# Attention scores in two halves with a bank each, and a new order and new offsets for all engines, in a language model layer with experts

### What is the reference?

```python
h = take(weight * (mask_u < 0.9) / 0.9, words, axis=0)      # [32, 128, 128]
h = h + attn(layernorm(h))
h = h + ffn(layernorm(h))

def attn(x):              # 8 query heads, 2 key/value heads, head width 64 (32 plain + 32 rotary)
    c_q, c_kv = rms(x @ W_DQ, q_ln_w), rms(x @ W_DKV, kv_ln_w)
    q = rms(concat(c_q @ W_UQ, rope(c_q @ W_QR)), q_head_norm_w)
    k = rms(concat(c_kv @ W_UK, rope(x @ W_KR)), k_head_norm_w)
    v = c_kv @ W_UV
    w = softmax(causal(q @ k.T / 8))
    return (w @ v + (x @ W_VR)) @ W_O

def ffn(x):               # 8 experts, the best 2 for each token, hidden width 512
    h = layernorm_affine(x, ln_g, ln_b)
    vals, idx = top_k(h @ w_r.T + b_r, 2)
    y = gelu(h @ W1[e] + b1[e]) @ W2[e] + b2[e]             # for every expert e
    return x + sum_k softmax(vals)[k] * y[idx[k]]
```

### Which lines change?

The scores, the row maximum, its scaling and the exponentials are split in two halves of four heads, with one bank of `sc` for each, so the scores of one half wait only for the exponentials of the same half of the tile before. The eight exponentials, before in groups of 3, 3 and 2, are now 2, 2, 3 and 1, and the last one runs in the next step. The offsets in `AT` and the order of the instructions on TensorE, ScalarE, VectorE and GpSimd are new; the instructions themselves are the same otherwise, and VectorE has one reduction and one small multiplication more per tile. In the expert stage VectorE packs the numbers of four blocks into one word, reads a word for every four blocks and takes each number by a shift and a mask; the number of blocks planned first falls from 33 to 32. In the prep, the transposes of the value and output weights move ahead of the first step, VectorE's constants move ahead of it as well, and the folds that hung in the steps stand between them. The list below is cut; left out are the moves of whole stages within `step`.

```diff
-PREP_SCALED, PREP_LATENT, PREP_ROUTER, PREP_ROWS, PREP_CENTRE, PREP_TURNED, PREP_WOR, PREP_ALL = 3, 5, 9, 13, 15, 17, 18, 19
+PREP_SCALED, PREP_LATENT, PREP_ROUTER, PREP_ROWS, PREP_TURNED, PREP_CENTRE, PREP_WOR, PREP_ALL = 3, 5, 9, 13, 15, 17, 18, 19
 
 
 AT = {
-    "xnT_ps": 0, "proj_q": 1, "proj": 1, "qT_ps": 2, "kT_ps": 2, "scores": 3, "pT_half_ps": 4, "pT_ps": 4, "oT_ps": 4,
-    "attn": 4, "rank_ps": 8,
-    "norm_exp": 0, "xn": 1, "squares": 2, "squares_q": 2, "qT": 2, "kT": 3, "exp0": 3, "exp3": 3, "exp6": 3, "pT_half": 4,
-    "pT": 4, "oT": 4,
-    "keep": 0, "ln1_stats": 0, "ln1_mv": 0, "ln1_x": 0, "norm_n1": 0, "norm_n2": 0, "norm_rs": 0, "keep_rs": 0, "shift": 0,
-    "xnT": 0, "v": 1, "rope_b": 2, "kv_x": 2, "rope_a": 2, "k_squares": 2, "q_squares": 2, "kv_inv": 2, "k_x": 2, "q_x": 2,
-    "head_x": 2, "logit_x": 2, "row_max": 2, "neg_max": 2, "inv_half": 3, "inv_sum": 3, "logit_in": 4, "h1": 4,
-    "ln2_stats": 4, "ln2_mv": 5, "ln2_x": 5, "logits": 5, "top": 6, "top_idx": 6, "pick": 6, "both": 6, "hn": 6, "rank": 8,
-    "slot": 8, "slot_f": 9,
-    "rope": 2, "k_norm": 3, "probn": 4, "probn_half": 4, "list": 10,
+    "xnT_ps": 0, "proj": 1, "proj_q": 1, "qT_ps": 2, "kT_ps": 2, "scores_a": 3, "scores_b": 3, "pT_half_ps": 4, "pT_ps": 4,
+    "oT_ps": 4, "attn": 4, "rank_ps": 6,
+    "norm_exp": 0, "xn": 0, "squares": 1, "squares_q": 1, "kT": 2, "qT": 2, "exp0": 3, "exp2": 3, "exp4": 3, "exp7": 4,
+    "pT_half": 4, "pT": 4, "oT": 4,
+    "ln1_stats": 0, "keep": 0, "ln1_mv": 0, "ln1_x": 0, "norm_n1": 0, "norm_n2": 0, "norm_rs": 0, "keep_rs": 0, "shift": 0,
+    "xnT": 1, "v": 1, "kv_x": 1, "k_squares": 1, "k_x": 1, "q_squares": 1, "q_x": 1, "logit_x": 1, "rope_a": 1, "rope_b": 2,
+    "kv_inv": 2, "head_x": 2, "row_max_a": 3, "row_max_b": 3, "neg_max_a": 3, "neg_max_b": 3, "inv_half": 3, "inv_sum": 4,
+    "h1": 5, "ln2_stats": 5, "logit_in": 5, "ln2_mv": 5, "ln2_x": 5, "logits": 5, "top": 6, "top_idx": 6, "hn": 6, "pick": 6,
+    "both": 6, "rank": 7, "slot": 7, "slot_f": 7,
+    "rope": 2, "k_norm": 2, "probn_half": 3, "probn": 4, "list": 8,
 }
 G_HEAD, G_LN2 = 2, 5
 LATE_LN2 = 29
@@ -96,7 +96,7 @@
     def at_most(tiles):
         return (2 * P * tiles + E * (P - 1)) // P
 
-    NA = -(-(2 * P * CUTS[0] - E * (P - 1)) // P)
...
-    NA = -(-(2 * P * CUTS[0] - E * (P - 1)) // P)
+    NA = -(-(2 * P * CUTS[0] - E * (P - 1)) // P) // UNROLL * UNROLL
...
-        block_ef = sb("block_ef", [P, NB])
+        block_ef = sb("block_ef", [P, -(-NB // UNROLL) * UNROLL])
+        four_e = sb("four_e", [1, -(-NB // UNROLL)], I32)
+        four_w = sb("four_w", [1, UNROLL])
+        four_x = sb("four_x", [1, NB - NA + UNROLL])
+        four_f = sb("four_f", [1, -(-NB // UNROLL)])
...
+            def score_heads(g, b):
+                r = slice(g * HD, (g + 1) * HD)
+                pe.matmul(sc[:, g * 512:(g + 1) * 512], ident_b[:], causal[:], start=True, stop=False, skip_group_check=True)
+                for c in range(G):
+                    at = g * 512 + c * P
+                    last = pe.matmul(sc[:, at:at + P], qT[r, b, c, :], kT[r, b, :], start=False, stop=(c == G - 1),
+                                     skip_group_check=True)
+                last.then_inc(s["scores"], 1)
...
-                if active(st, AT["scores"]):
-                    i, b = st - AT["scores"], (u - AT["scores"]) % 2
+                if active(st, AT["scores_a"]):
+                    i = st - AT["scores_a"]
                     pe.wait_ge(s["qT"], i + 1)
                     pe.wait_ge(s["kT"], i + 1)
-                    upto(pe, "probs", st - AT["scores"])
-                    for g in range(KVH):
-                        pe.matmul(sc[:, g * 512:(g + 1) * 512], ident_b[:], causal[:], start=True, stop=False, skip_group_check=True)
-                    for c in range(G):
-                        for g in range(KVH):
-                            r = slice(g * HD, (g + 1) * HD)
-                            at = g * 512 + c * P
-                            last = pe.matmul(sc[:, at:at + P], qT[r, b, c, :], kT[r, b, :], start=False, stop=(c == G - 1),
-                                             skip_group_check=True)
-                    last.then_inc(s["scores"], 1)
-                at_scores(st)
+                    upto(pe, "probs_half", i)
+                    score_heads(0, (u - AT["scores_a"]) % 2)
                 if active(st, AT["pT_half_ps"]):
...
+                if active(st, AT["scores_b"]):
+                    i = st - AT["scores_b"]
+                    pe.wait_ge(s["qT"], i + 1)
+                    pe.wait_ge(s["kT"], i + 1)
+                    upto(pe, "probs", i)
+                    score_heads(1, (u - AT["scores_b"]) % 2)
...
+            turn_values()
             step(0, 0)
             pe.wait_ge(s["cols_in"], 64)
             pe.wait_ge(s["prep_v"], PREP_ROUTER)
             step(1, 1)
             centre_router()
-            turn_values()
+            fold_router()
             step(2, 2)
-            pe.wait_ge(s["prep_v"], PREP_CENTRE)
+            fold_residual()
             pe.wait_ge(s["consts"], 2)
             step(3, 3)
             pe.wait_ge(s["prep_v"], PREP_ALL)
-            for st in range(4, STEPS):
+            for st in range(4, STEPS + 1):
                 step(st, st % U)
-            step(STEPS, STEPS % U)
-            turn_block(1)
-            hide_block(1)
-            step(STEPS + 1, (STEPS + 1) % U)
             for t in range(4, STEPS_C):
                 if t == RANK_LAST:
                     rank_group(NT - 1, pt[:, 512:512 + E * (U + 2)])
...
+            def exp_heads(i, b, heads_of):
+                for h in heads_of:
+                    last = act.activation(prob[:, b, h * P:(h + 1) * P], sc[:, h * P:(h + 1) * P], ACT.Exp,
+                                          bias=nmax[:, b, h:h + 1], scale=rs[:, i + G_HEAD, place(h):place(h) + 1],
+                                          accum_out=lsum[:, b, h:h + 1])
+                return last
...
+                if active(st, AT["exp7"]):
+                    i, b = st - AT["exp7"], (u - AT["exp7"]) % 2
+                    exp_heads(i, b, range(7, 8)).then_inc(s["probs"], 1)
...
+                if active(st, AT["exp0"]):
+                    i, b = st - AT["exp0"], (u - AT["exp0"]) % 2
+                    act.wait_ge(s["neg_max"], 2 * i + 1)
+                    reused(act, "probn_half", i)
+                    exp_heads(i, b, range(0, 2))
...
+                if active(st, AT["exp4"]):
+                    i, b = st - AT["exp4"], (u - AT["exp4"]) % 2
+                    act.wait_ge(s["neg_max"], 2 * i + 2)
+                    reused(act, "probn", i)
+                    exp_heads(i, b, range(4, 7))
...
+            def pack(lo, hi):
+                x = four_x[0:1, 0:(hi - lo) * U].rearrange("p (g k) -> p g k", k=U)
+                link(dve.tensor_tensor(x, block_ef[0:1, lo * U:hi * U].rearrange("p (g k) -> p g k", k=U),
+                                       four_w[0:1, :].unsqueeze(1).to_broadcast([1, hi - lo, U]), ALU.mult))
+                link(dve.tensor_reduce(four_f[0:1, lo:hi], x, AX.X, ALU.add))
+                dve.tensor_copy(four_e[0:1, lo:hi], four_f[0:1, lo:hi])
 
...
+            def max_heads(b, g):
+                dve.tensor_reduce(rmax[:, b, g * G:(g + 1) * G], sc[:, g * 512:(g + 1) * 512].rearrange("p (h k) -> p h k", k=P),
+                                  AX.X, ALU.max, negate=True).then_inc(s["row_max"], 1)
+
+            def scale_max(i, b, g):
+                dve.tensor_tensor(nmax[:, b, g * G:(g + 1) * G], rmax[:, b, g * G:(g + 1) * G], rs[:, i + G_HEAD, g:H:KVH],
+                                  ALU.mult).then_inc(s["neg_max"], 1)
 
...
-                if active(st, AT["row_max"]):
-                    i, b = st - AT["row_max"], (u - AT["row_max"]) % 2
-                    dve.wait_ge(s["scores"], i + 1)
-                    dve.tensor_reduce(rmax[:, b, :], sc[:].rearrange("p (h k) -> p h k", k=P), AX.X, ALU.max,
-                                      negate=True).then_inc(s["row_max"], 1)
...
-                if active(st, AT["neg_max"]):
-                    i, b = st - AT["neg_max"], (u - AT["neg_max"]) % 2
-                    dve.wait_ge(s["row_max"], i + 1)
-                    dve.wait_ge(s["norm_rs"], i + G_HEAD + 1)
-                    reused(dve, "probs", i)
-                    by_group = lambda ap: ap.rearrange("p (g c) -> p g c", g=KVH)
-                    dve.tensor_tensor(by_group(nmax[:, b, :]), by_group(rmax[:, b, :]),
-                                      rs[:, i + G_HEAD, 0:H].rearrange("p (c g) -> p g c", g=KVH),
-                                      ALU.mult).then_inc(s["neg_max"], 1)
...
+                if active(st, AT["neg_max_b"]):
+                    i, b = st - AT["neg_max_b"], (u - AT["neg_max_b"]) % 2
+                    dve.wait_ge(s["row_max"], 2 * i + 2)
+                    dve.wait_ge(s["norm_rs"], i + G_HEAD + 1)
```

(160 more changed lines are left out.)

350 lines of the change are left out of this document (160 added, 190 removed).

### What does the profiler show before the change?

How to read it: one execution, slowest core, us unless ns; L and a number is a source line. 1 busy time by engine, 2 the same in 40 slices (tenths; PEclk the granted TensorE clock), 3 DMA queues, 4 the chain that set the end, 5 groups by cost and what they waited for, 6 DMA issues and landing times.

```text
span 516.5 us, 12653 instructions
## 1 busy us (share of the span) xinstructions
PE 413.2 (80%) x2888; PEld 306.3 (59%) x2888; DVE 353.0 (68%) x1661; ACT 369.5 (72%) x1324; POOL 304.5 (59%) x345
## 2 busy tenths in 40 slices
PE   3767787788788787788788678679797989998892
PEld 1353554554454454455455345459796979998781
DVE  3665787777877876877877877735745455567675
ACT  1337788788788887887887868677564758776662
POOL 6635667567567567577566457746756654644342
PEclk9959999999999999999999989989998999999997
DMA  4000094000000000000000000212222232235555
GB/s 98 21 6 11 12 307 119 11 10 13 12 13 11 12 12 17 23 23 22 22 27 18 21 16 28 57 28 65 78 63 66 82 94 75 78 112 162 156 138 160
DMA packets 35447, 29.64 MB, mean 57 GB/s; under 512 B 9336, under 2 KB 30656, under 8 KB 35376
## 3 DMA queue, kind: packets, MB, share of 16 engines
q1 hardware_dynamic: 26384, 17.12, 12.7%
q0 software_dynamic: 6368, 11.04, 6.9%
q10 hardware_dynamic: 2624, 0.68, 0.6%
HBM read 16.81 MB, written 12.01 MB: 56 GB/s over the span
## 4 chain that ended last, share of the span: by engine, by line
PE 40%; DVE 22%; issue 17%; ACT 11%; POOL 3%; DMA 2%; DVEq 2%; SPq 2%; ACTq 0%; POOLq 0%
PE pj L665 9%; PE sc L702 7%; PE qo L686 4%; PE sc L686 4%; DVE qh L1183 4%; PE pj L763 3%; PE sc L697 3%; ACT prob L939 2%; ACT kT_b L874 2%; PE pj L737 2%; PE ms L773 2%; ACT prob L920 2%; DVE rope_bb L1169 2%; PE ms L653 1%; ACT xn_b L868 1%
## 5 line engine op out<-in xcount | busy, mean ns | idle before, releaser
L481 POOL DMA_INDIRECT slots_y<-ysb,y_idx x71 | 70.1, 988 | 67.8 <-DVE ysb L1462 51.6
L846 ACT ACTIVATE hid_b<-pj,ws 128x128 f32<-128x128 f32 x284 | 81.2, 369 | 34.9 <-PE pj L665 34.8
L665 PE MATMUL pj<-xsT_b,ws 128*128 128x128 f32 x568 | 79.3, 284 | 5.1 <-ACT xsT_b L837 2.3
L438 POOL TENSOR_TENSOR qh<-qh,rope_bb 128x320 f32<-128x320 f32 x32 | 27.4, 856 | 86.0 <-DVE qh L1183 86.0
L665 PEld LDWEIGHTS pj<-xsT_b,ws 128*128 128x128 f32 x568 | 71.1, 197 | 8.0 <-issue 5.1
L1446 DVE COPY ws<-w1x 128x644 f32 x71 | 37.6, 532 | 53.3 <-ACT hid_b L846 30.0
L399 POOL DMA_INDIRECT listed_x<-hn_all,pos_all x64 | 63.8, 996 | 15.1 <-issue 13.9
L1357 DVE TENSOR_REDUCE rmax<-sc 128x8 f32<-128x1024 f32 x32 | 39.2, 1225 | 37.9 <-PE sc L702 36.7
L728 PE MATMUL pt<-pT_b,vt 128*64 128x512 f32 x128 | 34.5, 611 | 29.8 <-ACT pT_b L894 29.8
L894 ACT ACTIVATE pT_b<-pt,rs_all 128x512 f32<-128x512 f32 x32 | 22.0, 687 | 47.5 <-PE pt L711 47.5
L837 ACT ACTIVATE xsT_b<-ms,b_col,g_col 128x128 f32<-128x128 f32 x71 | 33.4, 471 | 19.1 <-PE ms L653 18.9
(11 more groups left out here) (242 smaller groups left out, 1074.1 us busy)
## 6 DMA issues: line engine op xcount, KB each, us to landing
xs<-listed_x SPq DMA_DIRECT2D x71, 65.0 KB, 2.0
y<-slots_y SPq DMA_DIRECT2D x31, 128.0 KB, 2.4
w1x<-in_L_ffn_W SPq DMA_DIRECT2D x1, 2048.0 KB
out<-res_all SPq DMA_DIRECT2D x26, 64.0 KB
slots_y<-ysb,y_idx POOLq DMA_INDIRECT x71, 2.6
listed_x<-hn_all,pos_all POOLq DMA_INDIRECT x64, 2.3
listed_x<-spare SPq DMA_DIRECT2D x15, 65.0 KB
res_all<-in_L_tok_weight,words_T POOLq DMA_INDIRECT x32, 2.5
```

The lines of the kernel that those rows point to most:

```text
L481: pool.indirect_dma_start(slots_y, bass.IndirectOffsetOnAxis(ap=y_idx[:, n % OR:n % OR + 1], axis=0), ysb[:, n % OR, :], None).then_inc(y_ ...
L665: last = pe.matmul(pj[:, b * 512 + c * P:b * 512 + (c + 1) * P], ws[:, n % WR, c * P:(c + 1) * P], xsT[:, b, :], start=True, stop=True)
L846: last = act.activation(hid[:, b, c, :], pj[:, b * 512 + c * P:b * 512 + (c + 1) * P], ACT.Gelu, bias=ws[:, w, C_B1 + c:C_B1 + c + 1])
```

### How fast was the old version?

| what | value |
|---|---|
| median of 3 runs | 520.39 us |
| the profiled execution's own time | 518.23 us |
| its span in the profile | 516.5 us |
| TensorE busy | 413.2 us (80%) |
| ScalarE busy | 369.5 us (72%) |
| VectorE busy | 353.0 us (68%) |
| GpSimd busy | 304.5 us (59%) |
| mean granted TensorE clock | 0.967 |

### Faster or slower?

The edit saved 7.1% of the run time.

The changed kernel takes 480.58 us (median, 476.98 to 481.55), the kernel before 517.38 us over all its runs: a ratio of 0.9293, with a 95% interval of 0.9209 to 0.9377. The profiled execution took 481.55 us, its span is 478.7 us.

What follows compares the result with a forecast made beforehand. The prediction took a ring of waits through ScalarE, TensorE and VectorE to bound the attention step, with no engine full. From 520.4 us, 24 us saved in about 30 steps gave 496, taken as 498 us, range 483 to 518.

Steps and rivals of the forecast that it cites:

- The saving in the attention steps: Attention pipeline: step from 9.83 to about 9.0 us, 0.8 us saved in about 30 steps, 24 us in all.
- the ring: Attention step of 9.83 us: set by waits from last exponential through transposed keys to all scores, with no engine full.
- its cure: Attention scores in halves: next scores start while the other half's exponentials run, attacking ScalarE's 1.48 + 0.27 us idle.
- the sum: Attention cost count: a second reduction and small multiplication on VectorE, about 0.27 us a step; no added TensorE work.
- half of the idle time: Attention step: the new order gives back this share, reaching about 9.0 us, above floors of VectorE 8.0 and ScalarE 8.2.
- The expert stage: Expert products, TensorE nearly full: time should hardly change, as packed numbers spare VectorE register reads it can afford.
- The prep: Moved work at the kernel's start: could give or cost about 2 us; nothing counted.
- The new ring through projection, copy, squares and norm: Attention, rival: shorter offsets make hops between engines set 10.2 us a step, 531 us; slower by over 2% given 0.10.

### Why was the prediction right in direction and too low in size?

The main cause of the measured gain is that the halves and the new order work together in the attention pipeline: 24.5 of the 37.8 us between the two profiled executions. The changed kernel takes 480.6 us; with its order but whole scores it took 547.4 us, and the old order with the halves alone took 546.9 us, both slower than the kernel before (517.4 us, and 515.8 beside these two runs). The second cause is the expert stage, 12.2 us shorter, and about 10 us of that are the packed expert numbers: with four register reads in a row put back the changed kernel took 491.4 us, and its expert stage 163.1 instead of 152.8.

**The saving in the attention steps: right in size.** I forecast a step of 9.0 us and 24 us saved. From the fifth tile to the last the step went from 9.70 to 8.79 us on average, 24.5 us in 27 steps. Near 210 us, where I had read the step, it went further, from 9.83 to 8.48 us.

**What sets the old step: the ring right, its cure wrong in part.** A ring is a closed series of waits through several engines, which each step has to run through. I wrote that after the last exponential ScalarE goes on to the transposed keys, and that TensorE waits for those before it makes all the scores; but I put the cure down to the halves, by which the next scores start while exponentials of the other half still run. With the halves alone the kernel took 546.9 us, 6% more. The old ring ran through ScalarE's order, and only the new order opens it. The chain of waits of the kernel before shows it (start, length, instruction):

```profile
202.62 0.63 ACT prob L939 x3
203.25 0.38 ACT qT_b L948
203.62 0.49 ACT xn_b L868
204.11 0.33 ACT kT_b L874
204.45 0.14 issue
204.58 0.30 PE ms L773
204.88 0.43 PE sc L697 x2
205.31 1.12 PE sc L702 x16
```

The queries, the next input and the keys of the next scores were evicted after all eight exponentials, so no bank that came free earlier could be used. The new order evicts keys and queries ahead of the last four exponentials. The chain of waits of the kernel after, over one step:

```profile
210.87 0.21 PE sc L704
211.09 1.09 PE sc L707 x8
212.17 0.59 PE pt L723 x4
212.76 0.77 PE pj L732 x2
213.53 0.86 PE pj L738 x2
214.39 0.44 PE pt L745 x4
214.82 0.21 PE sc L704
215.04 1.08 PE sc L707 x8
216.12 1.01 PE pt L761 x4
217.13 0.59 PE qo L770 x4
217.72 0.11 PE ms L777
217.83 1.19 PE pt L786 x8
219.02 0.23 PE pt L787 x2
219.25 0.11 PE ms L793
```

All of it is TensorE, 8.49 us with no gap: the first half's scores (219.58 us in the next step) run under the last four exponentials (which start from 218.78 to 220.09 us), and the second half's are no longer waited for. The order in its turn needs the halves: without them ScalarE stood idle 2.45 + 0.32 us in a step, and the step took 10.87 us.

**The price on TensorE: missing from the sum.** I counted 0.27 us a step more for VectorE and nothing for TensorE. The scores of a half use one group of heads, whose products have 64 rows, one half of the array's 128; two such groups no longer alternate, and by the chains above 16 products take 1.09 + 1.08 us, not 1.12 (the timeline, where neighbours overlap, has 1.16 for each group of eight and for the sixteen). With the old order and only the halves added, the step grew by 1.02 us. The Trainium skill's page "TensorE: Matmul & The Clock Gate", section "Part 3: Packing small matmuls — row/col tiling", says that small products at different tile positions run concurrently in the array. The trace agrees, with 1.12 us for sixteen that alternate against 1.09 for eight that don't, but the groups that alternate also write different banks of `sc`, and no run here parts the two. TensorE's busy time in a step rose by less than the 1.05 us of the scores, from 7.93 us (40.34 of 50 us at 9.83 a step) to 8.48; why it rose by less wasn't traced. ScalarE has 7.83 us of work in that step and VectorE 7.91, so TensorE became the first limit. With 0.43 us of its work a step left out (the causal mask) the kernel took 473.2 us and the step fell by 0.22 us, not more, with the other two engines 95% busy at that point. That the sum for the attention part came out right is therefore partly luck: I gave half of the idle time back without saying what would keep the rest, and the new step is set by work of TensorE for which the sum had nothing.

**The expert stage: the step that failed.** I wrote that it "should hardly change: the packed numbers spare VectorE register reads it can afford", and the range from 483 to 518 us missed by 2.4 us at its lower end for that reason: the stage became 12.2 us shorter (165.0 to 152.8), and without them the kernel would have taken about 493 us. With 12 us more on top of the forecast gain of 22 my sum gives 486; of the 6 us that are left, 3 are the kernel before itself, which took 517.4 us in the comparison and not the 520.4 that I started from. VectorE was busy only 58% of the stage (95.84 of 165.0 us), but it read four registers in a row. In the chain of waits of the kernel before, the end of one of four:

```profile
360.51 0.30 DVEq L1443
...
360.84 0.18 DVEq L1443
...
361.06 0.02 DVEq L1443
...
361.31 0.74 DVE ws L1446
```

A read takes 0.6 us with its gaps, so four hold VectorE for about 2.4 us while the biases, the outputs and the next weights wait. The packed numbers alone on the kernel before took 505.9 us against 515.7. One read ahead of each block, unpacked, took 478.8 us, as good as the packed word. The row that should have warned me stood on the page of before:

```profile
L1446 DVE COPY ws<-w1x 128x644 f32 x71 | 37.6, 532 | 53.3 <-ACT hid_b L846 30.0
```

VectorE was idle 53.3 us ahead of its 71 weight copies; in the changed kernel it still is for 29.8 us.

The four reads don't cost the same everywhere. Time in us from the first product on the rows of one block (the transpose into `ms`) to that of a later one:

| blocks | before | changed | changed, four reads in a row | before, packed numbers |
|---|---|---|---|---|
| 0 to 4 | 17.8 | 14.2 | 18.1 | 14.9 |
| 4 to 24 | 50.1 | 39.1 | 42.5 | 44.3 |
| 24 to 36 | 25.9 | 30.8 | 31.1 | 25.8 |
| 36 to 52 | 30.7 | 30.6 | 30.8 | 30.6 |
| 52 to 64 | 28.0 | 25.7 | 28.8 | 26.3 |

In the steady middle, from block 36 to 52, the reads cost nothing that can be seen. The loss lies in the first blocks, up to the 24th and behind the 52nd. A part of it is the clock: with the four reads put back the granted clock was 0.66 and 0.69 in the two stretches of 5 us from 315 us on, after TensorE had been busy 6.85 of the 10 us before, and 1.00 in the changed kernel. What holds up the other places wasn't traced.

**The prep: nothing against it.** I counted nothing for it, and the first 72 us became 0.8 us shorter; no run has the prep alone.

**The new ring through projection, copy, squares and norm: didn't form.** I had given it 10.2 us a step. The squares run in the step of the projection now, and from 150 to 200 us ScalarE waited only for the transposed probabilities, 0.5 to 0.6 us a step.

### What carries over to other kernels?

When a step is a ring through several engines, read from the chain of waits which instruction stands ahead of the bottleneck on its engine, and change that place and the waits together: here each of the two changes alone cost over 5% (time ratios of 1.061 and 1.053), and both together gained. Before a group of small products is put in another order, look whether neighbours ran at the same time. On an engine that feeds the bottleneck, spread or pack register reads; a low busy share over a stage says nothing on a burst, which cost nothing in the stage's steady middle and some 10 us in the rest of it.

### What did the runs show that I had not expected?

- Whether score products of 64 rows alternate between the two halves of the array is worth nearly a factor of two: 1.12 us for 16 against 1.09 us for 8. Half of the array and bank changed together in these products, so which of the two it is stays open. A cut with two heads of each group in a half, to keep the alternation, would have both groups write one bank at the same time and wasn't tried.
- One register read ahead of each block costs the expert stage nothing that can be seen (151.0 us), four ahead of every fourth some 10 us, with the same 71 reads.
- The faster kernel waits longer for the rows of its blocks: 7.3 us of TensorE's idle time against 3.4 before, most of it in one hole. TensorE's timeline after, at a block whose rows come late:

```profile
382.67 0.48 PE L665 MATMUL ms<-ident_f,xs 128*128 128x128 f32 x1 [4.89 <-DMA xs<-listed_x]
```

And the granted clock of TensorE there (the fourth number), in a stretch of 10 us:

```profile
380.00:390.00 10.00, 7.33 (x43) 0.66 0.28 75
```

TensorE stood idle 4.89 us for the rows of a block, and the mean granted clock was 0.66 in the stretch where it came back, that is mostly the lower of its two levels; in the stretches after it was 1.00. What delays those rows was not tried.

- The gains multiply: the changed kernel without the packed numbers has 0.9481 of the time before, the packed numbers alone 0.9812; their product is 0.930, and the whole change has 0.9293.
